# Local attention layers: four tiles of squares, values copied after the squares, and the head copies on VectorE

## What was changed

The squares get four tiles instead of two, so that each of the four in a half step has its own. ScalarE squares the second pair between and behind the exponentials and copies both value banks after that. VectorE rotates the second pair first and then sums all the squares. The copies of the weighed heads out of the score banks go from ScalarE, where they stood ahead of the last copies of queries and keys, to VectorE, at the end of its half step. The three constants of GpSimd's Newton steps become columns that are broadcast.

```diff
-        squares = [sb(f"squares{i}", [P, QUAD]) for i in range(2)]
+        squares = [sb(f"squares{i}", [P, QUAD]) for i in range(4)]
...
-        step, twice, three, forty_thirds, eighty = (sb(n, [P, 32]) for n in ("step", "twice", "three", "forty_thirds", "eighty"))
+        step, twice = (sb(n, [P, 32]) for n in ("step", "twice"))
+        constants = sb("constants", [P, 3])
+        three, forty_thirds, eighty = (constants[:, n:n + 1] for n in range(3))
...
-                    link(nc.gpsimd.tensor_tensor(step[:], step[:], three[:], ALU.add))
+                    link(nc.gpsimd.tensor_tensor(step[:], step[:], three.to_broadcast([P, 32]), ALU.add))
...
                 def square(u, a, i):
                     n = 4 * u + 2 * a + i
                     act.wait_ge(rows_filled, n + 1)
-                    reached(act, reduced, n - 1)
-                    nc.scalar.activation(squares[i][:], rows_p[i][:], ACT.Square).then_inc(squared, 1)
+                    reached(act, reduced, n - 3)
+                    nc.scalar.activation(squares[2 * a + i][:], rows_p[i][:], ACT.Square).then_inc(squared, 1)
...
-                def move_heads(h, o):
-                    act.wait_ge(heads_filled, 4 * h + 4)
-                    for i in range(2):
-                        nc.scalar.activation(heads_t[:, 4 * o:4 * o + 4, tile_of(i)],
-                                             s_p[i][:].rearrange("p (n s) -> p n s", n=4), ACT.Copy).then_inc(heads_moved, 1)
...
                         exps(h, 0)
                         if not last:
-                            move_v(h + 2, 0, fill)
+                            square(h + 2, 1, 0)
                         exps(h, 1)
                         if not last:
                             if o == 1:
                                 move_x(g + 2, f_fill(g) + 2)
-                            square(h + 2, 1, 0)
+                            square(h + 2, 1, 1)
+                            move_v(h + 2, 0, fill)
                             move_v(h + 2, 1, fill)
-                            square(h + 2, 1, 1)
...
-                        move_heads(h, o)
                         if more:
                             move_qk(1 - o, turned + 1, 1)
...
                     for i in range(2):
                         n = 2 * a + i
+                        dve.wait_ge(squared, 4 * u + n + 1)
                         nc.vector.tensor_reduce(square_sums[:, 8 * n:8 * n + 8],
-                                                squares[i][:].rearrange("p (h d) -> p h d", d=HD), AX, ALU.add)\
+                                                squares[n][:].rearrange("p (h d) -> p h d", d=HD), AX, ALU.add)\
                             .then_inc(reduced, 1)
...
+                def move_heads(h, o):
+                    dve.wait_ge(heads_filled, 4 * h + 4)
+                    for i in range(2):
+                        nc.vector.tensor_copy(heads_t[:, 4 * o:4 * o + 4, tile_of(i)],
+                                              s_p[i][:].rearrange("p (n s) -> p n s", n=4)).then_inc(heads_moved, 1)
...
                         invert_sums(h, 1)
                         if not last:
-                            sum_squares(h + 2, 0)
+                            rotate(h + 2, o, 1)
                         if o == 1:
                             add_ffn(g)
                             row_stats(g + 1)
                         if not last:
-                            rotate(h + 2, o, 1)
+                            sum_squares(h + 2, 0)
                             sum_squares(h + 2, 1)
                             guess_factors(h + 2, o)
                         if o == 0:
                             add_output(g)
+                        move_heads(h, o)
```

More of the change, by code:

```diff
@@ L866, in norm @@
                     link(nc.gpsimd.tensor_tensor(step[:], step[:], minus_x[s][:], ALU.mult))
-                    link(nc.gpsimd.tensor_tensor(twice[:], step[:], forty_thirds[:], ALU.add))
+                    link(nc.gpsimd.tensor_tensor(twice[:], step[:], forty_thirds.to_broadcast([P, 32]), ALU.add))
                     link(nc.gpsimd.tensor_tensor(twice[:], twice[:], step[:], ALU.mult))
-                    link(nc.gpsimd.tensor_tensor(twice[:], twice[:], eighty[:], ALU.add))
+                    link(nc.gpsimd.tensor_tensor(twice[:], twice[:], eighty.to_broadcast([P, 32]), ALU.add))
                     link(nc.gpsimd.tensor_tensor(guess[:], twice[:], guess[:], ALU.mult))
@@ L1194, in start @@
                 def start():
-                    act.sem_inc(heads_moved, 1)
                     move_x(0, 0)
@@ L1371, in start @@
                     for constant, value in ((three, 3.0), (forty_thirds, 40.0 / 3), (eighty, 80.0)):
-                        nc.vector.memset(constant[:], value)
+                        nc.vector.memset(constant, value)
                     for o in range(2):
                         nc.vector.memset(qk[o][:, :, :, 0:W], 0.0)
+                    dve.sem_inc(heads_moved, 1)
                     dve.sem_inc(added, 1)
```

## What the kernel has to compute

```python
def attn_layer(x, Wqkv, qs, ksc, Wo):            # x = shift_tokens(x): half the features come from the token before
    q, k, v = jnp.split(x @ Wqkv, 3, -1)         # 16 heads of 64
    q = l2norm(q) * qs
    k = l2norm(k) * ksc
    q = q * cos * scale + rotate_half(q) * sin * scale
    k = k * cos / scale + rotate_half(k) * sin / scale
    out = local_attention(q, k, v)               # blocks of 32 queries see their own and the previous 32 keys
    return out @ Wo

def ffn_layer(x, g, bln, W1, b1, W2, b2):
    xn = (x - mu) / jnp.sqrt(var + 1e-05) * g + bln
    a, gate = jnp.split(xn @ W1 + b1, 2, -1)
    return a * gelu(gate) @ W2 + b2

for i in range(6):
    x = attn_layer(shift_tokens(x), ...) + x
    x = ffn_layer(shift_tokens(x), ...) + x
```

## Where the time went without the edit

| what | value |
|---|---|
| time, median of 3 runs | 6545.95 us (6543.94 to 6549.68) |
| time of the profiled execution | 6544.37 us |
| its span in the trace | 6542.7 us |
| busy over the span: TensorE, VectorE, ScalarE, GpSimd | 89%, 70%, 59%, 45% |
| 4000 to 4400 us, inside the local layers: TensorE busy | 355.52 us |
| same stretch: VectorE, ScalarE, GpSimd busy | 290.54, 252.10, 304.56 us |
| same stretch: granted TensorE clock, as a share of full speed | 1.00 |

### Profiler output for the unedited kernel

One profiled execution on the slowest core, in us unless ns is written; L12 is line 12 of the kernel. 1 busy time (PEld: TensorE's weight loads), 2 busy tenths in 40 slices (PEclk: granted clock), 3 DMA queues, 4 the chain that ended last, 5 costly groups with the idle time before them and its releaser, 6 DMA issues. The chain is left out here.

```text
span 6542.7 us, 220416 instructions
## 1 busy us (share of the span) xinstructions
PE 5829.0 (89%) x79014; PEld 4221.1 (65%) x79014; DVE 4579.2 (70%) x12490; ACT 3879.8 (59%) x9762; POOL 2929.2 (45%) x4451
## 2 busy tenths in 40 slices
PE   6999969999988888888888888888888888598997
PEld 5777657776665666666666666666666666466665
DVE  5777457776667777777777777777777777488288
ACT  4777547773235666666666666666666666365365
POOL 0000010000006777777777777777777777230220
PEclk9999979999999999999999999999999999799899
DMA  1000101110013333333343334334333433110310
GB/s 36 30 30 32 39 14 34 35 34 14 10 47 95 99 89 92 105 92 89 85 112 89 88 94 106 89 89 106 89 89 89 109 92 85 31 35 26 88 32 24
DMA packets 297461, 435.51 MB, mean 67 GB/s; under 512 B 56750, under 2 KB 139966, under 8 KB 296318
## 3 DMA queue, kind: packets, MB, share of 16 engines
q1 hardware_dynamic: 280958, 405.64, 23.5%
q0 software_dynamic: 7936, 24.28, 1.2%
q10 hardware_dynamic: 8448, 4.20, 0.2%
HBM read 256.81 MB, written 111.28 MB: 56 GB/s over the span
## 5 line engine op out<-in xcount | busy, mean ns | idle before, releaser
L854 POOL TENSOR_TENSOR l_rot<-l_rot,l_by_sin 128x512 f32<-128x512 f32 x768 | 960.8, 1272 | 261.1 <-DVE l_by_sin L1275 260.5
L1271 DVE TENSOR_TENSOR l_rot<-bank,l_cos 128x512 f32<-128x512 f32 x768 | 522.0, 680 | 691.2 <-ACT l_squares L1135 684.2
L875 POOL TENSOR_TENSOR l_rot<-l_rot,l_norms 128x512 f32<-128x512 f32 x768 | 776.5, 1042 | 43.2 <-POOL l_norms L870 42.9
L947 PE MATMUL bank<-ident,l_rot 128*128 128x128 f32 x3072 | 453.4, 281 | 369.4 <-ACT l_v_rows L1141 367.6
L933 PE MATMUL bank<-w_w,l_x 128*128 (+1 forms) x1536 | 755.3, 614 | 9.8 <-DVE l_by_sin L1275 2.0
L947 PEld LDWEIGHTS bank<-ident,l_rot 128*128 128x128 f32 x3072 | 332.0, 141 | 489.0 <-issue 409.7
L1135 ACT ACTIVATE l_squares<-bank 128x512 f32<-128x512 f32 x768 | 463.8, 604 | 290.8 <-DVE l_square_sums L1282 246.0
L380 POOL DMA_DIRECT2D a_w<-in_a x23 | 13.1, 568 | 1327.5 <-PE bank L452 1204.3
L514 ACT ACTIVATE a_probs<-bank,a_neg_max 128x256 f32<-128x256 f32 x792 | 364.4, 472 | 274.4 <-DVE a_neg_max L572 274.4
L1275 DVE TENSOR_TENSOR l_by_sin<-bank,l_sin 128x512 f32<-128x512 f32 x768 | 522.8, 681 | 4.2 <-POOL l_rot L854 4.2
L882 POOL TENSOR_TENSOR l_probs<-l_probs,l_inverse 128x512 f32<-128x512 f32 x384 | 396.4, 1043 | 270.5 <-DVE l_inverse L1311 270.5
(11 more groups left out here) (280 smaller groups left out, 13756.8 us busy)
## 6 DMA issues: line engine op xcount, KB each, us to landing
l_v<-l_values SPq DMA_DIRECT2D x768, 256.0 KB, 4.6
l_values<-l_v_rows SPq DMA_DIRECT2D x192, 512.0 KB, 2.8
a_x<-normed_t SPq DMA_DIRECT2D x320, 128.0 KB, 2.0
l_stage_rows<-inner SPq DMA_DIRECT2D x98, 128.0 KB, 4.5
w_w<-in_w SPq DMA_DIRECT2D x6, 2048.0 KB, 10.2
l_shifted_half<-inner SPq DMA_DIRECT2D x98, 63.5 KB
f_w<-in_f SPq DMA_DIRECT2D x9, 514.5 KB, 3.3
a_w<-in_a POOLq DMA_DIRECT2D x18, 256.0 KB, 2.9
```

What stands on the lines that cost most here:

```text
L854: nc.gpsimd.tensor_tensor(rot[s][n][:], rot[s][n][:], by_sin[n % 2][:], ALU.add).then_inc(summed, 1)
L875: nc.gpsimd.tensor_tensor(mine, mine, along(norms[s][:, 8 * n:8 * n + 8], HD), ALU.mult)\
L947: last = nc.tensor.transpose(t_p[i][:, tile_of(n)], rot[s][2 * a + i][:, tile_of(n)], core.ident[:])
L1271: nc.vector.tensor_tensor(rot[s][2 * a + i][:], rows_p[i][:], cos[:, i, :], ALU.mult)
```

## Forecast, written ahead of the run

TensorE was taken as nearest its limit in the local layers (355.52 of 400 us busy). Terms 1.27 + 0.63 - 0.60 = 1.30 us per half step, over some 190, gave 247 us; expected 6305 us, 6235 to 6400.

## Timing with the edit

Change in run time: -4.0%.

The changed kernel takes 6283.78 us (6280.73 to 6285.93, 4 runs) against 6547.4 us in the same job: 263.6 us less, ratio 0.9599 with a 95% interval of 0.9586 to 0.9611. The profiled execution took 6283.05 us. The whole difference lies in the local layers: from the first to the last rotation on VectorE it is 1980.7 to 5575.5 us before and 1983.7 to 5316.5 us after, 3594.8 against 3332.8 us. (On the page of the kernel before, GpSimd's 0.6 to 0.7 stands in the 13th to the 34th of the 40 slices, not in the 15th to the 36th.)

The account below looks back on a forecast made before the run.

Parts of the forecast that it names:

- the square's wait: Local layers, ScalarE: first square of the second pair waits for VectorE to sum the old tile; 1.27 us per half step goes.
- the wait for the first values: Local layers, ScalarE: an exponential stands behind this wait; copying the values last removes 0.63 us per half step.
- one more square ahead: Local layers, ScalarE: the second value copy gets another square ahead of it, costing 0.60 us per half step.
- the earlier value copy: ScalarE's second value copy comes 1.30 us earlier net, within TensorE's 1.90 us loss; 247 us over some 190 half steps.
- The head copies: Moved from ScalarE (2 x 0.595 us) to VectorE (about 2 x 0.68 us), fitting its 3.57 us idle time; priced at nothing.
- ScalarE's release: Freeing ScalarE of the head copies is worth little, since its next squares wait for TensorE's projection anyway.
- The way to a slower kernel: Transposes wait for weighted probabilities instead; VectorE's head copy replaces ScalarE's on the path: 32 us more, 6578 us; slower 0.05.
- small operations with broadcast columns: GpSimd's small operations were to stay the same.

## Looking back

### Why the prediction held, and where its sum was off

The prediction was 6305 us in a range of 6235 to 6400 us, faster with a chance of 0.92; the kernel took 6283.78 us, 263.6 us less than before.

**The main cause.** Before, ScalarE could not square the second pair of rows until VectorE had summed the first pair out of the same two tiles, 1.27 us per half step, and the copy of the values out of a transpose bank stood behind that square. TensorE needed this bank and stood still, 367.6 us in the run. With the tiles doubled and nothing else reordered, the kernel took 6288.49 us, 257.8 us less than before, and TensorE's wait was 115.7 us. With the same four tiles but the old wait kept, it took 6623.5 us: this one line is worth 335 us, the loss of the kernel before and 78 us more, most of it TensorE's lower clock. Over one iteration at a granted clock of 1.00 that kernel took 37.66 us, against 37.52 us before and 34.90 us with the tiles alone. The wait on the reused tile is the cause; neither where the tiles lie nor the constants as columns bring the gain.

**The sum.** It was: 1.27 us from the square's wait, 0.63 us from the wait for the first values, less 0.60 us for one more square ahead, 1.30 us each, 247 us in 190 half steps. Off 6545.95 us that gives 6299 us; for the 6 us from there to 6305 us the prediction has no term. The tiles alone took TensorE's wait down by 367.6 - 115.7 = 251.9 us, 1.31 us in each of 192. The last two terms cancel, as written, and the new order of ScalarE shows no gain: 6288.8 us with it and the head copies on ScalarE, against 6288.49 us with the tiles alone. In the whole change TensorE's wait fell by 267.6 us, 1.39 us each, so the mis-sized term is the earlier value copy, by 0.09 us or 17 us in all. The time doesn't follow this wait to the microsecond: from the tiles alone to the whole change the wait fell by another 15.7 us and the time by 4.7 us, which lies inside the overlapping intervals of the ratios. Inside a layer most iterations took 34.78 us with the whole change and 34.86 us with the tiles alone, but the five that cross into the next layer took 36.5 to 38.1 us in place of 35.6 us.

**The head copies.** They were priced at 2 x 0.68 us on VectorE and at nothing in time, because VectorE was idle 3.57 us before its next rotation. They took 0.686 us each, and moving them alone gave 6547.45 us against 6546.3, ratio 1.0002. So the price of nothing was right, but the reason was too simple. ScalarE's release was to be worth little because its next squares wait for TensorE's projection anyway. It was worth nothing, but that wait is the smaller part of it: with the move alone it grew from 1.8 to 13.2 us in a stretch of 400 us, while ScalarE waited 51.5 us for the transposes of queries and keys.

What counts is not whether VectorE has idle time in the half step but whether it reaches the copies before TensorE needs the banks for the next scores. In the changed kernel with ScalarE's old order (first values copied between the exponentials, the second ones between the squares) VectorE came late, TensorE waited 0.71 us per iteration, and the kernel took 6376.53 us; with the copies on ScalarE in that same kernel it took 6312.96 us. In the changed kernel an odd half step shows how close it is (timeline, then the same place with the head copies on ScalarE):

```profile
4240.68 1.09 PE L949 MATMUL bank<-ident,l_rot 128*128 128x128 f32 x8
4241.81 1.98 PE L935 MATMUL bank<-w_w,l_x 128*128 x4
4241.99 1.29 DVE L1311 COPY l_heads_t<-bank 128x512 f32<-128x512 f32 x2
...
4243.39 0.33 PEld L959 LDWEIGHTS bank<-l_mask_half,l_ident_half 128*128 128x128 bf16 x2 [0.43 <-issue]
...
4243.84 0.38 PE L959 MATMUL bank<-l_mask_half,l_ident_half 128*128 128x512 bf16 x1
```

```profile
4203.05 1.98 PE L935 MATMUL bank<-w_w,l_x 128*128 x4
4204.86 0.59 PE L959 MATMUL bank<-l_mask_half,l_ident_half 128*128 128x512 bf16 x2
```

The copies end at 4243.28. Two mask matmuls open the scores, and the changed kernel's trace holds one record for them, at 4243.84, with two weight loads from 4243.39 on. With the copies on ScalarE both are recorded, and the first starts 1.81 us after the projection ahead of it. An estimate by that distance puts the first of the changed kernel at 4243.62, 0.34 us behind the copies; in the 6376.53 us kernel, where it waited for them, it started 0.14 us behind them. So some 0.2 us are to spare.

**The way to a slower kernel.** It was that the transposes would only wait for the weighted probabilities instead and the head copy would come onto the path, 6578 us. The first half did not happen: TensorE's waits before the transposes fell by 267.6 us and no other grew to match. The head copy came onto the path in the kernel with ScalarE's old order, at 64 us, though by TensorE's wait for the banks of the next scores and not by VectorE's next rotation, and not in the changed one.

**GpSimd.** Its small operations with broadcast columns were said to stay the same, and they do: 0.24 us each with a column, 0.25 us with the full tile before.

### What to carry to other kernels

When the engine that bounds a stage waits, read what stood ahead of the releasing instruction in its engine's list: here the copy was late for the sake of a square that had nothing to do with it, and the wait for a reused tile ahead of it was worth 258 us with the tiles alone. Try the extra buffer alone before orders are changed and work is moved, for here it was nearly all of the gain. Work moved into another engine's idle time costs nothing only while that engine gets to it in time, and a reordering elsewhere can spoil that (64 us here).

### What the runs showed of the hardware

**Almost the same stall cost one kernel TensorE's clock and the other not.** In the kernel before, with a gap of 2.62 us ahead of the transposes, the granted clock behind it was 1.00 in the iteration at 4237 us. In the kernel with four tiles and the old wait the gap was 2.68 us, the granted clock fell to 0.50 in the iteration at 4204 us, and the sixteen matmuls of the output projection behind the transposes took 2.89 in place of 2.05 us. That happened in 14 of 25 iterations against 1 of 26, and is some 59 us of the run. The gap was 2.68 or 2.69 us in all 25, also in the 11 in which the sixteen matmuls took 2.04 or 2.05 us, so its length alone doesn't decide. The kernel before stood near a further loss that its profile hardly showed, and taking the stall away also takes that away: the changed kernel's gap is 0.21 us there. The Trainium skill, in "TensorE: Matmul & The Clock Gate", section "HAM oscillation — how this bites in real kernels", tells of a kernel that falls back to the lower clock at a wait in every iteration; this trace agrees in kind, in about half of the iterations.

**VectorE's small integer operation stretched behind GpSimd.** The first guess of the norm factors (128x32) took 0.18 us in 175 of 176 half steps of the kernel before (2000 to 5300 us). In the changed kernel it took 0.18 us in 95 of 189 and 1.18 to 1.20 us in the other 94, 0.683 us on average over the local layers. Each of the 94 began while GpSimd's rotary addition ran and ended 0.03 to 0.05 us after it; none of the 95 began beside one. In the half step shown it ends at 4241.85 against 4241.81 us:

```profile
4239.31 2.50 POOL L856 TENSOR_TENSOR l_rot<-l_rot,l_by_sin 128x512 f32<-128x512 f32 x2
...
4240.66 1.19 DVE L1287 TENSOR_SCALAR l_norms<-l_minus_x 128x32 int32<-128x32 int32 x1
```

The Trainium skill, in "SBUF — State Buffer", says that VectorE and GpSimd share a pair of ports as an exclusive lock, so that of an operation of VectorE in a two-port mode and one of GpSimd the later one waits for the whole of the other (section "SBUF: two separate sides"). The trace agrees in that the operation ends 0.04 us after GpSimd's; in which mode it runs, no run shows. It took 1.01 us longer than its 0.18 us in the odd half step shown, ahead of the head copies: in the changed kernel without harm, but in the kernel with ScalarE's old order, where it took 1.19 us as well, ahead of copies that TensorE waited for.
